# Context attention and the second routing in one stage, a reordered last stage, and loops of four in a Trainium2 kernel

## The chip, the cores and the metric

The kernel runs on one core of a Trainium2 chip. The metric is the time of one execution on the device, in microseconds (us); the median of three runs of the kernel before is 1858.67 us (1856.76 to 1860.1). The engines are PE (TensorE), DVE (VectorE), ACT (ScalarE), POOL (GpSimd) and SP (SyncE, which here only issues DMA transfers). Each runs its own stream of instructions in order, and the streams wait for each other through semaphores. PE's clock has two levels, 1.2 and 2.4 GHz; the profile shows the granted clock of a stretch as a share of 2.4 GHz.

## The reference

8192 tokens of 128 numbers pass four layers. Each layer adds an attention and then a feed-forward, both on normalised input:

```
x = x + L0_xattn(layernorm(x), ctx)         # gated cross attention
x = x + L0_ffn(layernorm(x))                # 7 SwiGLU experts, top 2, and a shared one
x = x + L1_xattn(layernorm(x), ctx, ctx)    # sigmoid attention
x = x + L1_ffn(layernorm(x))                # quantised feed-forward
x = x + L2_xattn(layernorm(x), ctx, ctx)    # softmax(x ctx^T / sqrt(128)) ctx, then W_out and b_out
x = x + L2_ffn(layernorm(x))                # 8 experts, the best one, times its probability
x = x + L3_xattn(layernorm(x), mask, ctx, ctx)  # masked softmax attention, queries projected
x = x + L3_ffn(layernorm(x))                # 16 experts, the best one's scale and bias
```

Layer 2's expert is the argmax of a softmax over 8 logits; its output is relu(t W1 + b1) W2 + b2, times the probability. Layer 3's expert gives `flat * scales[top] + biases[top]`.

## The kernel before

The tokens stay in SBUF as `x_sb`, in 16 blocks (`NB`) of 512 tokens; a block has 4 tiles (`TB`) of 128 tokens. The stages follow each other, each with one stream per engine, and each walks over the 16 blocks. Tensors carry the letter of their stage: a is gated attention, f routes and i runs layer 0's experts, b is sigmoid attention, h the quantised feed-forward, c the context attention of layer 2, g routes and j runs its experts, d is layer 3. The order of the work within a stage is the order in which each engine's `step` function is written; nothing schedules it later.

Stage c (line 819, with `projects_queries` false): DVE makes the norm (statistics, L106; mean and variance, L112; the normalised block, L151) with POOL's power between them (L122); PE turns the block (L158), ACT copies it (L975), PE makes the scores (L896, L899), DVE the negative maximum (`c_nmax`, L1018), ACT the exponentials (L964), DVE the inverse of their sum and the product (L1024, L1026), PE turns them (L907), multiplies with the context (L921) and with `W_out` (L930), DVE adds bias and result to x (L1036, L1038). One marker `c_nmax` is written in each step.

Stage g (`route_best`, line 2365): DVE makes the norm of the finished block in rows (L217) with POOL's power for two blocks at a time (L209); PE turns it (L224) and makes the logits (L2411), DVE finds the best expert (L2462 to L2477, marker `g_nmax`, L2469), ACT its probability (L2433), PE and DVE the row of each token in the expert's list (L1648 to L1674), and POOL scatters the four tiles to memory (L1684). At its start SP loads the expert weights of layer 2 (L2386); ACT and DVE split them (L2446, L2505) in the loop. At its end DVE makes the tables of the tiles (L1718 to L1742). Stage j (line 2515) then reads the rows back.

Stage d (line 1170) is unrolled, 20 steps with the blocks shifted against each other: step s takes block s through the scores, block s−1 through the attention, block s−2 through the norm of the feed-forward, block s−3 through the choice of the expert and block s−4 through the result. DVE adds the expert's result of layer 2 to block s+3 (`add_returned`, L1424), which SP loads from memory in the order load of returned rows (L1759), loads of the context (L1203, L1204), store of a finished block (L1212). The store waits for DVE's `finish` (L1500). ACT's exponentials (L1344) write one buffer, which PE's `turn_prob` (L1266) reads.

Stage i (`run_swiglu`) runs 70 tiles of 256 tokens: PE makes gate and up in two halves (L2252), turns the next tile's rows (L2240), reads the expert's number into a register (L2257) and multiplies with that expert's down matrix (L2263). PE and DVE walk in loops whose body has two tiles (`run_pairs`, line 240), ACT in loops of four (`run_ring`, line 262). At the end of stage h DVE's last residual (L2979) stands behind the norm of stage c's first block (`follow`).

Of the kernel before, what the change touches and what calls it, by code (L numbers as in the profile page):

```python
# [261 lines left out]
def run_ring(eng, step, n, ring):  # L262

    for j in range(ring):
        step(j, j, 0)
    with eng.Fori(1, n // ring) as h:
        for q in range(ring):
            step(h * ring + q, q, h)
    for j in range(n - n % ring, n):
        step(j, j % ring, j // ring)  # L270

# [547 lines left out]
def phase_context_attention(nc, res, sem, name, projects_queries):  # L819
    ph = Phase(nc, name)  # L820
    ln, ahead = (Norm(nc, ph, sem, res), None) if projects_queries else (res.early["c"], res.early["g"])
    returned = Returned(nc, ph, sem, res, res.routed2) if projects_queries else None
    ctxT = ph.sb("ctxT", [P, 2, BLK])
    ctx = ph.sb("ctx", [P, 2, TB, D])
    mask = ph.sb("mask", [2, 2, BLK])
    xT, qT = ph.sb("xT", [P, BLK]), ph.sb("qT", [P, BLK])
    prob, probT, attT = ph.sb("prob", [P, TB, P]), ph.sb("probT", [P, BLK]), ph.sb("attT", [P, BLK])
    nmax, total, inv = (ph.sb(n, [P, TB]) for n in ("nmax", "total", "inv"))
    outb = ph.sb("outb", [P, TB, D])
    bank_t, bank_q, bank_s0, bank_s1, bank_p, bank_a, bank_o = (ph.ps(f"bank{i}") for i in range(7))  # L830
    bank_s = [bank_s0, bank_s1]
    ctx_in, ctxT_in = ([sem(f"{name}_{n}{p}") for p in range(2)] for n in ("ctx_in", "ctxT_in"))
    xT_ps, xT_done, q_ps, q_done = (sem(f"{name}_{n}") for n in ("xT_ps", "xT_done", "q_ps", "q_done"))
    score_ps, nmax_done, exp_done = (sem(f"{name}_{n}") for n in ("score_ps", "nmax_done", "exp_done"))
    inv_done, prob_done, probT_ps, probT_done = (sem(f"{name}_{n}") for n in ("inv_done", "prob_done", "probT_ps", "probT_done"))
    att_ps, att_done, out_ps, outb_done, x_done = (sem(f"{name}_{n}") for n in ("att_ps", "att_done", "out_ps", "outb_done", "x_done"))
    scale = float(D) ** -0.5
    context_used = out_ps if projects_queries else att_ps
    lag = 1 if projects_queries else 2
    ctxT_dmas = 2 if projects_queries else 1  # L840
    with nc.Block() as block:
        @block.sync
        def _(sp):
            def load(i, p):
                after(sp, context_used, i - 1)
                waits_end(sp, res)
                sp.dma_start(ctx[:, p, :, :], res.ctx_dram[:, tiles(i), :]).then_inc(ctx_in[p], 16)

            def load_transposed(i, p):
                after(sp, score_ps, i - 1)  # L850
                waits_end(sp, res)
                sp.dma_start(ctxT[:, p, :], res.ctxT_dram[:, bass.ds(i * BLK, BLK)]).then_inc(ctxT_in[p], 16)
                if projects_queries:
                    sp.dma_start(mask[:, p, :], res.mask_dram[:, bass.ds(i * BLK, BLK)]).then_inc(ctxT_in[p], 16)

            def step(s, q, h):
                p = q % 2
                if peeled(s) + 2 < NB:
                    if returned:
                        returned.load(sp, s + 2, (q + 2) % 4)  # L860
                    load_transposed(s + 2, p)
                load(s, p)

            for i in range(2):
                if returned:
                    returned.load(sp, i, i)
                load_transposed(i, i)
            run_fours(sp, step, NB)

        @block.gpsimd  # L870
        def _(pool):
            if returned:
                ln.powers(pool)
            else:
                ln.later_powers(pool)
            ahead.first_powers(pool)

        @block.tensor
        def _(pe):
            def queries_transposed(i, p):  # L880
                after(pe, xT_done if projects_queries else q_done, i)
                ln.transpose(pe, i, p, bank_t, xT_ps)

            def queries(i):
                if projects_queries:
                    pe.wait_ge(xT_done, i + 1)
                    after(pe, q_done, i)
                    pe.matmul(bank_q[:, :], res.w_q3[:, :], xT[:, :], start=True, stop=True).then_inc(q_ps, 1)

            def scores(i, p, h):  # L890
                pe.wait_ge(ctxT_in[p], ctxT_dmas * slot(i, h, p))
                after(pe, exp_done, i - 1)
                if projects_queries:
# [4 lines left out]
                for t in range(TB):  # L898
                    op = pe.matmul(bank_s[p][:, bass.ts(t, P)], qT[:, bass.ts(t, P)], ctxT[:, p, bass.ts(t, P)],  # L899
                                   start=False, stop=True, skip_group_check=True)  # L900
# [174 lines left out]

# [2183 lines left out]
```

## Time and profile before

| | us |
|---|---|
| median of three runs | 1858.67 |
| profiled execution | 1857.85 |
| its span on the engines | 1856.0 |
| DVE busy in the span | 1237.2 (67%) |
| PE busy in the span | 1425.4 (77%) |
| ACT busy in the span | 853.7 (46%) |
| POOL busy in the span | 779.9 (42%) |
| mean granted clock | 0.841 |

Times in a row are microseconds from the start of the span unless marked ns. An engine's busy time is that of its instructions; issuing a DMA or waiting is not busy. A matmul's record overlaps the next one's. A square bracket behind a row says how long the engine stood idle before it and what ended that. SPq is SP's queue of DMA issues; its rows say how long the issue took, not the transfer.

### The profile page before, as it was taken

The page shows a single profiled execution, that of the slowest core. Times are in us where ns is not written, and L with a number is a line of the kernel's source. Part 1 is how long each engine was busy: PE and PEld are TensorE (multiplying, and loading weights), DVE is VectorE, ACT ScalarE, POOL GpSimd, SP SyncE. Part 2 cuts the span into 40 slices and gives each one's busy share as a digit, 9 for nine tenths or more (in the row PEclk, how much of TensorE's full clock was granted, in tenths as well). Part 3 has the DMA queues.
Part 4 walks back from the last instruction along what each step waited for, and adds up shares of the span by engine and source line. Part 5 has one row for each costly group of instructions (what it writes and reads, how often), then busy time and mean ns, then how long its engine had stood idle before and what let it go on. Part 6 is the DMA issues. An engine that isn't in the chain of part 4 may idle for free. (4 is left out here: it accounts for less than half of the span.)

```text
span 1856.0 us, 36693 instructions
## 1 busy us (share of the span) xinstructions
PE 1425.4 (77%) x9246; PEld 1168.5 (63%) x9247; DVE 1237.2 (67%) x4353; ACT 853.7 (46%) x2159; POOL 779.9 (42%) x896
## 2 busy tenths in 40 slices
PE   4999978998899999995965556478542886578886
PEld 3888857776899999993642333367432665355554
DVE  3888877776455555547977888778775554446655
ACT  2777733332344444331327888645222232446553
POOL 1222136766244444441129999511465566111110
PEclk9999989999899999997985666589555999668785
DMA  6111001113211111113410000022211222212210
GB/s 227 41 40 40 17 17 43 43 42 82 75 51 53 51 53 51 50 47 114 127 34 1 1 0 0 6 89 87 102 36 58 70 74 61 81 57 75 69 58 29
DMA packets 95265, 104.40 MB, mean 56 GB/s; under 512 B 12756, under 2 KB 70758, under 8 KB 94280
## 3 DMA queue, kind: packets, MB, share of 16 engines
q1 hardware_dynamic: 78512, 67.66, 12.6%
q0 software_dynamic: 12928, 26.67, 4.1%
q10 hardware_dynamic: 3736, 9.07, 1.4%
q8 instruction: 33, 0.54, 0.1%
q14 instruction: 56, 0.46, 0.1%
HBM read 69.73 MB, written 33.62 MB: 56 GB/s over the span
## 5 line engine op out<-in xcount | busy, mean ns | idle before, releaser
L2201 POOL DMA_INDIRECT routed_back<-i_result,i_dest x140 | 136.3, 974 | 216.0 <-ACT i_result L2298 192.6
L2333 DVE TENSOR_TENSOR norm_rows<-norm_rows,i_bank_u 128x512 f32<-128x512 f32 x140 | 96.3, 688 | 159.7 <-ACT norm_rows L2289 159.7
L1684 POOL DMA_INDIRECT routed_rows_in<-norm_rows,f_row_slot x128 | 127.2, 993 | 66.8 <-issue 66.8
L2263 PE MATMUL i_bank_y<-down_sb,norm_rows 128*128 x1120 | 140.0, 279 | 2.1 <-issue 0.7
L2263 PEld LDWEIGHTS i_bank_y<-down_sb,norm_rows 128*128 128x128 f32 x1120 | 130.3, 192 | 9.9 <-issue 9.4
L2289 ACT ACTIVATE norm_rows<-i_bank_g 128x512 f32<-128x512 f32 x140 | 83.7, 598 | 113.7 <-PE i_bank_u L2252 113.7
L1149 POOL TENSOR_TENSOR d_ln_rstd<-d_ln_var,minus_half 128x8 f32<-128x8 f32 (+1 forms) x20 | 28.3, 1416 | 219.6 <-DVE d_ln_var L1141 208.0
L2252 PE MATMUL i_bank_g<-i_x_hi,i_mine 128*128 128x256 f32 x560 | 113.8, 296 | 2.5 <-DVE i_x_lo L2321 2.5
L2252 PE MATMUL i_bank_u<-i_x_hi,i_mine 128*128 128x256 f32 x560 | 107.7, 285 | 0.0
L1933 ACT ACTIVATE f_silu<-f_bank_g 128x512 f32<-128x512 f32 x64 | 38.2, 597 | 125.3 <-PE f_bank_u L1870 120.1
L2328 DVE CAST i_mine<-f_parts 128x2048 fp32r x70 | 85.7, 1225 | 9.3 <-PEq L1828 9.1
L2298 ACT ACTIVATE i_result<-i_bank_y,i_dest 128x128 f32<-128x128 f32 x140 | 43.8, 364 | 100.2 <-PE i_bank_y L2263 100.2
L2104 POOL DMA_INDIRECT routed_back<-j_result,j_dest x72 | 70.4, 978 | 45.4 <-DVE j_result L2610 18.8
L2252 PEld LDWEIGHTS i_bank_g<-i_x_hi,i_mine 128*128 128x128 f32 x560 | 87.2, 193 | 3.2 <-DVE i_x_lo L2321 3.1
L2252 PEld LDWEIGHTS i_bank_u<-i_x_hi,i_mine 128*128 128x128 f32 x560 | 88.2, 194 | 0.0
L122 POOL TENSOR_TENSOR a_ln_rstd<-a_ln_var,minus_half 128x4 f32<-128x4 f32 x16 | 16.1, 1009 | 155.8 <-DVE a_ln_var L116 155.8
L2252 PE MATMUL i_bank_u<-i_x_lo,i_mine 128*128 128x256 f32 x280 | 79.8, 285 | 0.0
L2252 PE MATMUL i_bank_g<-i_x_lo,i_mine 128*128 128x256 f32 x280 | 79.7, 285 | 0.0
L1684 POOL DMA_INDIRECT routed_rows_in<-norm_rows,g_row_slot x64 | 62.3, 973 | 40.0 <-DVE g_row_slot L1674 25.1
L2796 PE MATMUL h_bank_h<-h_ident,h_u 128*128 128x128 f16 x256 | 31.4, 300 | 62.0 <-ACT h_u L2851 58.9
L1880 PE MATMUL f_bank_y<-down_sb,f_hid 128*128 128x128 f32 x512 | 71.3, 283 | 7.9 <-DVE f_hid L2016 7.7
L1880 PEld LDWEIGHTS f_bank_y<-down_sb,f_hid 128*128 128x128 f32 x512 | 63.8, 191 | 18.0 <-DVE f_hid L2016 15.3
(414 smaller groups left out, 4548.4 us busy)
## 6 DMA issues: line engine op xcount, KB each, us to landing
i_rows<-routed_rows_in SPq DMA_DIRECT2D x70, 130.0 KB
b_returned_y<-routed_back SPq DMA_DIRECT2D x32, 256.0 KB, 3.5
j_rows<-routed_rows_in SPq DMA_DIRECT2D x72, 64.5 KB
x_sb<-in_x SPq DMA_DIRECT2D x16, 256.0 KB, 2.7
a_ctxT<-in_ctxT SPq DMA_DIRECT2D x16, 256.0 KB, 2.7
b_ctxT<-in_ctxT SPq DMA_DIRECT2D x16, 256.0 KB
c_ctxT<-in_ctxT SPq DMA_DIRECT2D x16, 256.0 KB, 2.7
c_ctx<-in_ctx SPq DMA_DIRECT2D x16, 256.0 KB, 2.8
```

The source lines that it names most:

```text
L1684: pool.indirect_dma_start(out=self.r.rows_in, out_offset=bass.IndirectOffsetOnAxis(ap=index, axis=0), in_=rows[:, c, p, t, :], in_offset=N ...
L1880: op = pe.matmul(bank_y[:, bass.ts(t, P)], hid[:, c % 2, bass.ts(t, P)], down[:, SH, c, :], start=(c == 0 and t == 0), stop=(c == CH - 1), ...
L1933: act.activation(silu[:, c % 2, :], bank_g[c % 2][:, :], ACT.Silu).then_inc(silu_done, 1)
L2104: pool.indirect_dma_start(out=self.r.back, out_offset=bass.IndirectOffsetOnAxis(ap=self.dest[:, e:e + 1], axis=0), in_=self.result[:, q, : ...
L2201: pool.indirect_dma_start(out=routed.back, out_offset=bass.IndirectOffsetOnAxis(ap=dest[:, q, a, 0:1], axis=0), in_=result[:, q % 2, a, :] ...
L2252: op = pe.matmul(bank[k][:, bass.ts(a, WIDE)], mine[:, p, w, bass.ts(c, P)], x[:, p, :], start=(term == 0), stop=(term == 2))
L2263: op = pe.matmul(bank_y[p][:, bass.ts(a, D)], hid[:, p, c // 2, c % 2, bass.ts(a, P)], down[:, bass.ds(e, 1), c, :].rearrange("p a d -> p ...
L2289: act.activation(silu[:, k, :, :], bank_g[k][:, :].rearrange("p (a n) -> p a n", a=2), ACT.Silu).then_inc(silu_done, 1)
L2298: op = act.activation(result[:, p, a, :], bank_y[p][:, bass.ts(a, D)], ACT.Copy, scale=share[:, q, a, 1:2])
L2328: dve.tensor_copy(mine[:, p, :, :], parts[:, bass.ds(e, 1), :, :].rearrange("p e k n -> p (e k) n")).then_inc(mine_done, 1)
L2333: dve.tensor_tensor(hid[:, p, k, :, :], silu[:, k, :, :], bank_u[k][:, :].rearrange("p (a n) -> p a n", a=2), ALU.mult)\
L2796: op = pe.transpose(bank_h[k][:, t, c, :], low_half(u[:, p, 2 * k + t, bass.ts(c, P)]), ident16[:, :])
```

## The change

1. Stages c and g become one unrolled stage, `attend_and_route`, of 22 steps (s from −2 to 19). Step s takes block s through the scores, s−1 through the attention, s−2 through the residual, s−3 through norm and logits, s−4 through placing and scattering. The class `JointNorm` of stage d is used in it: DVE makes statistics of two blocks, POOL one power for both, ACT writes both normalised blocks. ACT's exponentials have two buffers, and their sum is applied in DVE's residual instead of in a product of its own. POOL adds `b_out` to x, last in its step. The weights are loaded behind the first three context loads. In stage h `follow` goes, so that the norm of the first block is written by ACT in the new stage.
2. Stage d keeps its instructions, but PE, ACT and DVE run them in another order, and its exponentials have two buffers.
3. In stage i, PE and DVE use loops of four tiles, and PE's register load stands between the two halves of gate and up.

```diff
+    def power(self, pool, s):
+        c = self.columns(s)
+        pool.wait_ge(self.var_done, s + 4)
+        after(pool, self.front_done, at_most(s + 3))
+        after(pool, self.back_done, at_most(s - self.behind))
+        pool.tensor_tensor(self.rstd[:, c], self.var[:, c], self.res.minus_half[:, c], ALU.pow).then_inc(self.rstd_done, 1)
...
         def _(sp):
...
+            load_transposed(0, 0)
+            load_transposed(1, 1)
+            load(0, 0)
             for dst, src in ((w1_raw[:, :, :], res.dram["w1_2"]), (w2[:, :, :, :], res.dram["w2_2"]),
...
+            run_steps(step, 0, NB - 1)
...
+            def add_bias(i):
+                pool.wait_ge(ln.front_done, i + 1)
+                xb = res.x[:, tiles(i), :]
+                pool.tensor_tensor(xb, xb, b_out, ALU.add).then_inc(shifted, 1)
+
             def step(s, q, h):
...
+                if -3 < s < NB + 2:
+                    ln.power(pool, s)
+                if s == 4:
+                    dp.blank_rows(pool)
+                if 4 <= s:
+                    dp.scatter(pool, s - 4, q, rows)
+                if 0 <= s + 1 < NB:
+                    add_bias(s + 1)
...
         def _(pe):
...
+                if 2 <= s < NB + 2:
+                    project(s - 2)
+                if 1 <= s <= NB:
+                    turn_prob(s - 1, (q + 1) % 2)
+                if 3 <= s:
+                    turn_back(s - 3, (q + 1) % 4)
+                    route(s - 3)
+                if 1 <= s <= NB:
+                    attend(s - 1, (q + 1) % 2, h * 2 + (q - 1) // 2)
+                if 0 <= s + 1 < NB:
+                    scores(s + 1, (q + 1) % 2, h * 2 + (q + 1) // 2)
+                if 0 <= s + 2 < NB:
+                    turn_front(s + 2)
+                if 3 <= s:
+                    dp.ranks(pe, s - 3, bank_k)
...
+            def residual(i, q):
+                dve.wait_ge(out_ps, i + 1)
+                dve.wait_ge(shifted, i + 1)
+                dve.wait_ge(inv_done, i + 1)
+                for t in range(TB):
...
+                    op = dve.scalar_tensor_tensor(out=xt, in0=bank_o[:, bass.ts(t, P)], scalar=inv[:, q, t:t + 1], in1=xt,
+                                                  op0=ALU.mult, op1=ALU.add)
```

Stage d, ACT's exponentials, and stage i, PE:

```diff
-            def exponentials(i):
+            def exponentials(i, p):
                 act.wait_ge(nmax_done, i + 1)
-                after(act, probT_ps, i)
+                after(act, probT_ps, i - 1)
...
-            def step(j, p, h):
+            def step(j, q, h):
+                p = q % 2
                 gate_up(j, p, 0)
+                if behind(j, 1):
+                    read_expert(j - 1, 1 - p)
                 gate_up(j, p, 1)
...
-            run_pairs(pe, step, n)
+            run_ring(pe, step, n, 4)
```

POOL's order in the routing before, the end of stage g's loop body (`g_ln_rstd` is the power for two blocks, `routed_rows_in` the scatter of one):

```order
L55 REGISTER_ALU
L209 TENSOR_TENSOR g_ln_rstd<-g_ln_var,minus_half 128x8
L1678 REGISTER_ALU
L1684 DMA routed_rows_in<-norm_rows,g_row_slot 76032x129 x4
L1678 REGISTER_ALU
L1684 DMA routed_rows_in<-norm_rows,g_row_slot 76032x129 x4
L255 REGISTER_ALU
L255 COMPARE_AND_BRANCH
```

POOL's order in one step of the joint stage of the changed kernel (`c_ln_rstd` is the power for two norms, `routed_rows_in` the scatter of a block, `x_sb` the bias):

```order
L340 TENSOR_TENSOR c_ln_rstd<-c_ln_var,minus_half 128x8
L342 TENSOR_TENSOR c_ln_shift<-c_ln_moments,c_ln_rstd 128x8
L344 TENSOR_SCALAR c_ln_shift<-c_ln_shift 128x8
L1451 DMA routed_rows_in<-norm_rows,c_row_slot 76032x129 x4
L2199 TENSOR_TENSOR x_sb<-x_sb,rows_sb 128x512
```

A step of POOL now holds a whole power for two norms, four scatters and an addition of 128 x 512.

DVE's order in stage d before, from the end of one step into the next:

```order
L1494 TENSOR_TENSOR d_scaled<-d_scaled,d_bank_e 128x256 x2
L1500 TENSOR_TENSOR d_result<-d_scaled,x_sb 128x512
L1418 TENSOR_REDUCE d_nmax<-d_bank_s 128x4
L1445 TENSOR_SCALAR d_glog<-d_bank_r,rows_sb 128x4
L1447 TENSOR_TENSOR d_scored<-d_bank_r,rows_sb 128x64
L1424 SCALAR_TENSOR_TENSOR x_sb<-d_returned_y,routed_share,x_sb 128x128 x4
L1431 RECIPROCAL d_inv<-d_total 128x4
L1452 TENSOR_SCALAR d_sgate<-d_thg 128x4
```

The same place in the changed kernel (`d_result` is finish, `d_returned_y` is read by `add_returned`, `d_nmax` is the maximum):

```order
L1245 TENSOR_TENSOR d_scaled<-d_scaled,d_bank_e 128x256 x2
L1182 RECIPROCAL d_inv<-d_total 128x4
L1251 TENSOR_TENSOR d_result<-d_scaled,x_sb 128x512
L1175 SCALAR_TENSOR_TENSOR x_sb<-d_returned_y,routed_share,x_sb 128x128 x4
L1196 TENSOR_SCALAR d_glog<-d_bank_r,rows_sb 128x4
L1198 TENSOR_TENSOR d_scored<-d_bank_r,rows_sb 128x64
L1169 TENSOR_REDUCE d_nmax<-d_bank_s 128x4
L1203 TENSOR_SCALAR d_sgate<-d_thg 128x4
```

Finish and `add_returned` now stand next to each other, and the maximum has moved behind three other instructions.

## Rows read from the trace of the kernel before

**Rows 1.** Windows: busy PE, PEld, DVE, ACT, POOL; clock; DMA share; GB/s

```profile
1210.00:1302.00 92.00, 72.02 (x486) 61.05 (x484) 76.31 (x274) 49.59 (x174) 14.77 (x15) 0.91 0.28 86
1313.00:1420.00 107.00, 50.04 (x351) 43.03 (x351) 76.43 (x536) 31.87 (x151) 67.60 (x65) 0.50 0.20 71
1711.00:1725.00 14.00, 10.83 (x54) 7.71 (x54) 9.04 (x51) 9.32 (x29) 2.11 (x3) 0.88 0.24 77
1580.90:1856.00 275.10, 208.45 (x864) 141.69 (x864) 147.99 (x806) 142.57 (x385) 37.31 (x60) 0.72 0.20 62
```

**Rows 2.** By tile, the step markers: ns least, median, most; first and last start

```profile
L1018 DVE TENSOR_REDUCE c_nmax<-c_bank x16: 681/684/692, 1209.8 to 1298.0; 128x4 f32<-128x512 f32 x16
L2469 DVE TENSOR_SCALAR g_nmax<-g_top x16: 169/170/361, 1315.0 to 1418.8; 128x4 f32<-128x4 f32 x16
L1418 DVE TENSOR_REDUCE d_nmax<-d_bank_s x16: 681/684/692, 1597.8 to 1807.5; 128x4 f32<-128x512 f32 x16
```

**Rows 3.** Timeline, first and last of attention and routing: start, us, [idle before]

```profile
1204.33 1.09 PE L158 MATMUL c_bank<-ident_sb,norm_rows 128*128 128x128 f32 x4 [5.96 <-PEq L3195]
1427.73 0.96 POOL L1684 DMA_INDIRECT routed_rows_in<-norm_rows,g_row_slot  x1 [0.30 <-issue]
```

**Rows 4.** Timeline of POOL, a power pair and a scatter

```profile
1704.54 1.67 POOL L1149 TENSOR_TENSOR d_ln_rstd<-d_ln_var,minus_half 128x8 f32<-128x8 f32 x1 [11.26 <-DVE d_ln_var L1141]
1706.57 0.24 POOL L1153 TENSOR_SCALAR d_ln_shift<-d_ln_shift 128x8 f32<-128x8 f32 x1
1364.13 0.95 POOL L1684 DMA_INDIRECT routed_rows_in<-norm_rows,g_row_slot  x1 [0.31 <-issue]
```

**Rows 5.** Groups by line and form: busy us, mean ns of one, idle before

```profile
L2736 POOL TENSOR_TENSOR h_y<-h_y,rows_sb 128x512 f32<-128x512 f32 x16 | 20.2, 1265 | 1.3
L1165 ACT ACTIVATE d_xhat<-x_sb,d_ln_shift,d_ln_rstd 128x128 f32<-128x128 f32 x64 | 26.4, 497 | 6.9 <-POOL d_ln_shift L1153 6.9
```

**Rows 6.** Timeline of DVE, the rows' norm of one block in the routing

```profile
1362.02 1.12 DVE L217 TENSOR_SCALAR norm_rows<-x_sb,g_ln_moments,g_ln_rstd 128x128 f32 x4
```

**Rows 7.** Timeline of PE, one projection at either level of the clock

```profile
1235.32 1.06 PE L930 MATMUL c_bank<-w_out_sb,c_attT 128*128 128x128 f32 x8
1302.87 2.00 PE L930 MATMUL c_bank<-w_out_sb,c_attT 128*128 128x128 f32 x8
```

**Rows 8.** DMA issues: KB, median us to landing

```profile
g_b<-in_b SPq DMA_DIRECT2D x1, 512.0 KB, 11.0
```

**Rows 9.** Timeline, the end of the quantised feed-forward

```profile
1196.19 2.19 PE L2805 MATMUL h_bank_o<-h_w2q,h_hT 128*128 128x128 bf16 x16
1201.27 1.13 DVE L2979 SCALAR_TENSOR_TENSOR x_sb<-h_bank_o,h_f_slot,x_sb 128x128 f32<-128x128 f32 x4
```

**Rows 10.** Timeline of the last stage, from one step to the next

```profile
1705.14 0.69 DVE L1500 TENSOR_TENSOR d_result<-d_scaled,x_sb 128x512 f32<-128x512 f32 x1
1705.86 0.34 SPq L1212 DMA_DIRECT2D out_dram<-d_result  x1
1706.31 0.38 SPq L1759 DMA_DIRECT2D d_returned_y<-routed_back  x1
1709.11 1.14 DVE L1424 SCALAR_TENSOR_TENSOR x_sb<-d_returned_y,routed_share,x_sb 128x128 f32<-128x128 f32 x4 [0.27 <-DMA d_returned_y<-routed_back]
1709.93 0.37 ACT L1344 ACTIVATE d_prob<-d_bank_s,d_nmax 128x128 f32<-128x128 f32 x1 [1.99 <-issue]
```

**Rows 11.** Timeline of PE in the first routed experts' loop

```profile
734.36 0.38 PE L2240 MATMUL i_bank_t<-ident_sb,i_rows 128*128 128x128 f32 x2
734.72 2.05 PE L2263 MATMUL i_bank_y<-down_sb,norm_rows 128*128 x16
739.48 0.38 PE L2240 MATMUL i_bank_t<-ident_sb,i_rows 128*128 128x128 f32 x2
744.44 0.38 PE L2240 MATMUL i_bank_t<-ident_sb,i_rows 128*128 128x128 f32 x2
```

**Rows 12.** By line, the bias addition of the quantised feed-forward on DVE

```profile
L2984 DVE TENSOR_TENSOR x_sb<-x_sb,rows_sb x16: 691/1344/1631, 1009.1 to 1202.4; 128x512 f32<-128x512 f32 x8, 128x512 f32 x8
```

More of the change, by code:

```diff
@@ L2422, in _, with exponentials @@
+                if 0 <= s + 2 < NB:
+                    turn_front(s + 2)
+                if 3 <= s:
+                    dp.ranks(pe, s - 3, bank_k)
+            run_steps(step, -2, NB + 3)
         @block.scalar
         def _(act):
-            def turned(i):
+            def exponentials(i, p):
+                act.wait_ge(nmax_done, i + 1)
+                after(act, probT_ps, i - 1)
+                after(act, inv_done, i)
+                for t in range(TB):
+                    op = act.activation(prob[:, p, t, :], bank_s[:, bass.ts(t, P)], ACT.Exp, bias=nmax[:, t:t + 1], accum_out=total[:, t:t + 1])
+                op.then_inc(exp_done, 1)
@@ new lines, in expert_exponentials, with split @@
+                op.then_inc(exps_done, 1)
+            def split(e):
+                act.wait_ge(w_in, 64)
+                act.activation(w1_hi[:, e, :], w1_raw[:, e, :], ACT.Copy).then_inc(split_hi, 1)
+            def step(s, q, h):
+                if 3 <= s:
+                    after(act, eT_ps, s - 6)
+                    ln.normalise(act, s, s - 3, TB, rows[:, 0, (q + 1) % 4, :, 0:D], dp.scattered[(q + 1) % 4], dp.scatters() * ((s - 3) // 4))
+                if 0 <= s < NB:
+                    exponentials(s, q % 2)
+                if 3 <= s:
+                    turned_back(s - 3)
+                if 1 <= s <= NB:
+                    turned_prob(s - 1)
+                if 0 <= s + 2 < NB:
+                    ln.normalise(act, s, s + 2, 0, xhat, xT_ps, s + 2)
+                if 0 <= s - 6 < E2:
+                    split(s - 6)
+                if 3 <= s:
+                    expert_exponentials(s - 3)
+                if 1 <= s <= NB:
+                    attention(s - 1)
+                if 0 <= s + 2 < NB:
+                    query(s + 2)
+                if s == NB - 1:
@@ new lines, in step @@
+            def step(s, q, h):
+                attending, routing, placing = 0 <= s < NB, 3 <= s < NB + 3, 4 <= s
+                if attending:
+                    maximum(s)
+                if placing:
+                    share(s - 4)
+                    dp.place_rows(dve, s - 4, bank_k)
+                    dp.place_picked(dve, s - 4)
+                if 2 <= s < NB + 2:
+                    residual(s - 2, (q + 2) % 4)
+                if placing:
+                    dp.place_sum(dve, s - 4)
+                if 2 <= s < NB + 2:
+                    dve.wait_ge(x_done, s - 1)
+                if s > -3:
+                    ln.statistics(dve, s)
+                if placing:
+                    dp.place_index(dve, s - 4, q)
+                if s > -3:
+                    ln.aggregate(dve, s)
+                    ln.variance(dve, s)
+                if s == NB + 3:
@@ L2507, in _ @@
+                if 0 <= s - 7 < E2:
+                    split(s - 7)
+                if routing:
+                    first_index(s - 3)
+                    choose(s - 3)
+                if attending:
+                    inverses(s, q)
+                if 2 <= s < NB + 2:
+                    dp.mark(dve, s - 2, (q + 2) % 4, (s - 2) // 4, rows)
             dp.setup(dve)
-            dp.mark(dve, 0, 0, 0, rows)
-            dp.mark(dve, 1, 1, 0, rows)
-            ln.statistics(dve, 2, 1)
@@ L2511, in _ @@
-            run_fours(dve, step, NB)
+            run_steps(step, -2, NB + 4)
     ph.close()
```

651 lines of the change are left out of this document (244 added, 407 removed).

## The prediction

> **What bounds the kernel now.** I first read the windows by stage [rows 1], then the marker that each stage writes once a block [rows 2], which gives the length of a step, and then single rows of the timeline for what stands in a step. The reader is to see in [rows 1] that the two stages before the last are limited by different things. In context attention (1210 to 1302) PE is busy 72.02 of 92 us and DVE 76.31, while POOL has 14.77. In the routing behind it (1313 to 1420) POOL is busy 67.60 of 107, DVE 76.43, while PE has 50.04 at a granted clock of 0.50, the lower of its two levels, and ACT 31.87. No engine is full in either, since within a stage the engines hand each block on. The steps come from the markers [rows 2]: (1298.0 − 1209.8)/15 = 5.88 us in attention, (1418.8 − 1315.0)/15 = 6.92 in routing, (1807.5 − 1597.8)/15 = 13.98 in the last stage. The stretch that the joint stage replaces runs from 1204.33 to the end of the last scatter, 1427.73 + 0.96 = 1428.69 [rows 3]: 224.4 us. What follows the scatter (the rows have to come back from memory) is the same before and after.
>
> The sum is made against the profiled execution, 1857.85 us (span 1856.0 and 1.85 around it), 0.8 under the median of the runs shown.
>
> **The joint stage.** For each engine, the busy time of a step is that of the two old stages, less what goes and with what comes:
>
> - POOL: one power for both norms with what follows it, 1704.54 to 1706.57 + 0.24 = 2.27 us [rows 4]; four scatters of 0.95 with 0.31 of issue between them [rows 4], 5.04; the bias addition, 1.27 (the same shape in the quantised feed-forward [rows 5]). Sum 8.6.
> - ACT: 49.59/92 × 5.88 = 3.17 and 31.87/107 × 6.92 = 2.06 [rows 1, 2], and two norms of a block, 26.4/16 = 1.65 each [rows 5]. Sum 8.5.
> - DVE: 76.31/92 × 5.88 = 4.88 and 76.43/107 × 6.92 = 4.94, less two norms of 1.12 [rows 6]: 7.6 at most, since the product of the exponentials leaves too.
> - PE: 72.02/92 × 5.88 = 4.6 at clock 0.91 and 50.04/107 × 6.92 = 3.24 at 0.50. One projection takes 1.06 us at the upper and 2.00 at the lower level [rows 7], a factor of 1.89, so 4.6 (18% of the time at the lower level) is 4.0 at the upper, 3.24 is 1.7, and the whole 5.7 at the upper level and 10.7 at the lower. At the kernel's mean of 0.84, a third of the time at the lower, it is 7.3.
>
> So POOL has the longest floor, with ACT beside it. The old steps were longer than their busiest engine by 5.88/4.88 = 1.20 and 6.92/4.94 = 1.40. I take 1.15, just under the lower of them, because the second buffer of the exponentials and the shifted blocks loosen the hand-overs: 8.6 × 1.15 = 9.9 us. The ends are 8.6, each hand-over hidden, and 8.6 × 1.40 = 12.1.
>
> There are 22 steps. From the first instruction to the first maximum 1209.8 − 1204.33 = 5.5 us as now. Steps 0 to 2 have no routing yet: 3 × 5.88 = 17.6. Steps 3 to 15 hold everything: 13 × 9.9 = 128.7. Steps 16 to 18 have no attention scores: 3 × 6.92 = 20.8. For the last placing and the tables I take 7.0, of the 9.9 us that now lie between the last marker and the end of the last scatter [rows 2, 3], as about 3 of them fall into step 18. One thing is added: the weights of the experts are now issued on SP's queue behind the first three context loads, and the last of the four landed 11.0 us after its issue [rows 8]. Issued by about 1207, they hold back the third block's transposed context until about 1219, while its scores could begin a step after the first maximum, at 1215.7; I take 3.0. The sum is 182.6 instead of 224.4: **−42**. With 8.6 it is −58, with 12.1 −13.
>
> Ahead of it, the last residual of the quantised feed-forward (1201.27) waited behind the next stage's norm, though PE had its bank ready at 1196.19 + 2.19 = 1198.38 [rows 9]: −2.9, and +1.65 for ACT's first norm, which nothing hides then: **−1.2**.
>
> **The last stage.** In 1711 to 1725, at clock 0.88, PE is busy 10.83/14 × 13.98 = 10.8 us of a step, ACT 9.3 and DVE 9.0 [rows 1, 2]. ACT waits 1.99 us ahead of its exponentials at 1709.93 [rows 10], for the single buffer to be turned; the second buffer takes this out of the chain. What comes late next is in the order of DVE. Finish, store, load of returned rows and `add_returned` hang on one another through SP's queue: finish ends at 1705.83, the store is issued at 1705.86, the load behind it at 1706.31, and `add_returned` starts at 1709.11 on its arrival [rows 10]. That is 3.28 us, in which DVE now does the maximum and the scores of the router. In the changed order `add_returned` follows finish at once, and the other instructions of DVE queue behind it. So wherever a step adds a returned block and the step before has stored one (steps 5 to 12, 8 intervals) DVE's own 9.0 and the hole of 3.28 add up to 12.3; with a little of other waits I take 12.6. The other 7 of the 15 intervals go at PE's 10.8. 8 × 12.6 + 7 × 10.8 = 176.4 instead of 209.7: **−33**. Without the hole, 15 × 10.8, it is −48; if the 8 stay at 14.0, −22.
>
> **The first experts' loop.** PE walks in pairs: from 734.36 to 739.48 are 5.12 us, to 744.44 4.96 [rows 11]. In the longer step 0.36 us lie between turning the rows and the down matrix, where the register load stands. Half as many loop passes and an earlier load should take off 0.16 us in most of the 35 longer steps: **−5**. If all excess goes, −10; if the load holds PE between the halves in each of 70 steps by 0.16, +11.
>
> Sum: −42 − 1 − 33 − 5 = −81, so 1777 us.
>
> **A rule against the change.** DVE's bias addition, 0.691 us at its fastest, took 1.344 in the middle and 1.631 at most [rows 12], in the stage in which POOL adds the same shape [rows 5]: one lost nearly the time of the other. The joint stage puts POOL's addition and power beside DVE in each step. The Trainium skill, "SBUF — State Buffer", section "SBUF: two separate sides", says that DVE and GpSimd share a pair of ports as an exclusive lock, which a DVE operation wants in a two-port mode or with two SBUF inputs, and that the loser blocks for the whole instruction; the row agrees. DVE's statistics and its sums with a PSUM bank would, by that section, not want it, so I don't put it into the forecast.
>
> **Rivals.**
>
> 1. *Everything hands on in time.* Joint steps at POOL's 8.6 and last steps at PE's 10.8: −58 − 1 − 48 − 10 = −117, 1741 us. For it: the unrolled order has two buffers and spare steps between the hand-overs. Against it: no stage of now reaches its busiest engine's time. 15%.
> 2. *DVE loses POOL's time.* In each full joint step DVE's 7.6 grow by the power's and the addition's 2.27 + 1.27 to 11.1, and with few hand-overs hidden to 11.7: 13 × 1.8 = 23 more, sum −58, 1800 us. For it: [rows 12]. Against it: most of DVE's operations there have one SBUF input. 10%.
> 3. *The hole stays as dear as the wait that it replaces*, 14.0 in 8 steps (−22), and the joint step is 12.1 (−13), the loop gives nothing: with the −1, −36, 1822 us. For it: the old ratio of 1.40 in routing. Against it: the order of the new stage puts each consumer a step later. 13%.
> 4. *Slower: PE stays at 1.2 GHz through both stages*, as it does in the routing now (0.50 [rows 1]). The joint step is then 10.7 × 1.15 = 12.3: 13 × 2.4 = 31 more, so −11. In the last stage PE was busy 208.45/16 = 13.0 us a block at clock 0.72, which is 8.7 at the upper and 16.4 at the lower level: 15 × 16.4 = 246 instead of 210, +36. With −1 and −5 the sum is +19, 1877 us. It decides once the last stage's clock stays under about 0.6. Against it: attention now holds 0.91 with PE busy 78%, and the joint step keeps PE busier than the routing did. 5%.
>
> **How the numbers follow.** The forecast has 57%; its own range, 9.3 to 10.6 in the joint step and 12.0 to 13.2 in the last, is 1765 to 1791. The range for 8 in 10 takes in rival 1 and rivals 2 and 3: 1738 to 1824. A measurement of this kernel can tell 0.2%, 3.7 us, from no change; rivals 1 to 3 and the forecast are all faster by more than that, and rival 4 slower; between 3 and 4 lies a little: faster 94%, same 2%, slower 4%.
>
> **What would show it.** Right: joint steps of 9 to 10.6 us, with POOL and ACT busy over 80% of them and the routing's low clock gone; in the last stage steps near 12.6 with DVE idle about 3 us ahead of `add_returned`, released by the load, and steps near 10.8 once nothing is loaded. Wrong: joint steps over 11 us with DVE's small operations stretched beside POOL's (rival 2), steps whose clock is 0.50 (rival 4), last steps of equal length with and without the load, a longer experts' loop, or a head of the joint stage that waits for the third block's context by much more than 3 us.

## The result and the profile after

| | before | after |
|---|---|---|
| median | 1859.38 us (4 runs, 1856.76 to 1862.1) | 1755.63 us (4 runs, 1751.14 to 1761.11) |
| profiled execution | 1857.85 us | 1752.79 us |
| its span | 1856.0 us | 1751.0 us |
| mean granted clock | 0.841 | 0.871 |

The ratio of the changed kernel's time to the time before is 0.9443 (95% interval 0.9409 to 0.9477): faster, by about 104 us, where 82 were forecast (1777 against a median of 1858.67). That is inside the range of 1738 to 1824, but below the forecast's own narrower range of 1765 to 1791.

The two spans, cut at the same places of the program, show where the 105 us lie:

| stretch | before, us | after, us | difference | forecast |
|---|---|---|---|---|
| first experts' loop, first to last turning of rows | 354.3 | 347.1 | −7.2 | −5 |
| from there to the first instruction of attention | 380.6 | 377.7 | −2.9 | −1 |
| attention and routing, to the end of the last scatter | 224.4 | 177.3 | −47.1 | −42 |
| rows back from memory, second experts | 152.2 | 153.4 | +1.2 | 0 |
| last stage, to its first maximum | 16.9 | 16.3 | −0.6 | 0 |
| last stage, first to last maximum | 209.7 | 173.0 | −36.7 | −33 |
| last stage, behind the last maximum | 48.5 | 36.7 | −11.8 | 0 |

First the markers of a block's step by tile, as in [rows 2] (nanoseconds least, median and most, first and last start). In the changed kernel c_nmax is the maximum of attention, c_ntop that of the routing.

```profile
L2365 DVE TENSOR_REDUCE c_nmax<-c_bank_s x16: 691/692/692, 1199.9 to 1333.3; 128x4 f32<-128x512 f32 x16
L2396 DVE TENSOR_SCALAR c_ntop<-c_top x16: 170/171/971, 1227.9 to 1363.2; 128x4 f32<-128x4 f32 x16
L1169 DVE TENSOR_REDUCE d_nmax<-d_bank_s x16: 681/682/692, 1541.3 to 1714.3; 128x4 f32<-128x512 f32 x16
```

Attention and routing now have one step between them: (1333.3 − 1199.9)/15 = 8.9 us on average, against 5.88 and 6.92 one after the other. The last stage's step is (1714.3 − 1541.3)/15 = 11.5 us, against 13.98.

The windows of the changed kernel, with the columns of [rows 1]: the middle of the joint stage, one step of the last stage, the whole of the last stage.

```profile
1250.00:1320.00 70.00, 55.41 (x425) 47.33 (x426) 61.59 (x351) 61.66 (x225) 55.36 (x63) 0.88 0.29 86
1631.50:1644.00 12.50, 10.02 (x54) 6.29 (x54) 8.99 (x51) 8.83 (x26) 2.11 (x3) 0.91 0.27 84
1524.98:1751.00 226.02, 182.01 (x864) 125.77 (x864) 148.03 (x806) 141.50 (x385) 37.59 (x60) 0.78 0.24 76
```

In the joint stage four engines are busy between 79% and 88% of the time: ACT 61.66 of 70 us, DVE 61.59, PE 55.41, POOL 55.36. The routing's clock of 0.50 is gone; it is 0.88. POOL's busy share is not the largest, but its records leave out the 0.30 us of issue between scatters. This shows only in its timeline.

The timeline of POOL over one step, with one row of DVE in it (start, us, engine):

```profile
1260.41 1.09 POOL L1451 DMA_INDIRECT routed_rows_in<-norm_rows,c_row_slot  x1 [0.53 <-issue]
1264.33 0.96 POOL L1451 DMA_INDIRECT routed_rows_in<-norm_rows,c_row_slot  x1 [0.30 <-issue]
1265.10 1.54 DVE L332 TENSOR_SCALAR c_ln_var<-c_ln_moments 128x8 f32<-128x8 f32 x1
1265.31 1.28 POOL L2199 TENSOR_TENSOR x_sb<-x_sb,rows_sb 128x512 f32<-128x512 f32 x1
1266.72 1.67 POOL L340 TENSOR_TENSOR c_ln_rstd<-c_ln_var,minus_half 128x8 f32<-128x8 f32 x1
1268.76 0.24 POOL L344 TENSOR_SCALAR c_ln_shift<-c_ln_shift 128x8 f32<-128x8 f32 x1
1269.53 1.09 POOL L1451 DMA_INDIRECT routed_rows_in<-norm_rows,c_row_slot  x1 [0.53 <-issue]
```

From the first scatter of one block (1260.41) to that of the next (1269.53) POOL goes through four scatters, bias, power, shift and scatter again; the only holes are 0.3 us between scatters and 0.5 ahead of the first. That is 9.12 us. The marker's steps there are 9.0 to 9.9. The fifth row is of use later: DVE's write of the variance, 8 numbers a partition, took 1.54 us and ended as POOL's addition ended.

The ends of the joint stage, as in [rows 3 and 9]: the last residual of the feed-forward on DVE, the first norm of the new stage on ACT, the last scatter on POOL.

```profile
1191.22 1.13 DVE L2930 SCALAR_TENSOR_TENSOR x_sb<-h_bank_o,h_f_slot,x_sb 128x128 f32<-128x128 f32 x4 [1.14 <-PE h_bank_o L2756]
1194.26 1.65 ACT L356 ACTIVATE c_xhat<-x_sb,c_ln_shift,c_ln_rstd 128x128 f32<-128x128 f32 x4 [4.17 <-PEq L3143]
1370.59 0.96 POOL L1451 DMA_INDIRECT routed_rows_in<-norm_rows,c_row_slot  x1 [0.30 <-issue]
```

The residual now follows PE's bank ([1.14 <-PE h_bank_o]) and no longer the next stage's norm. The stage runs from 1194.26 to 1370.59 + 0.96 = 1371.55.

The hole that the prediction spoke of in the last stage, as in [rows 10]: finish, store, load of the returned rows, addition.

```profile
1638.37 0.69 DVE L1251 TENSOR_TENSOR d_result<-d_scaled,x_sb 128x512 f32<-128x512 f32 x1
1639.09 0.34 SPq L959 DMA_DIRECT2D out_dram<-d_result  x1
1639.55 0.38 SPq L1526 DMA_DIRECT2D d_returned_y<-routed_back  x1
1642.44 0.88 DVE L1175 SCALAR_TENSOR_TENSOR x_sb<-d_returned_y,routed_share,x_sb 128x128 f32<-128x128 f32 x3 [3.38 <-DMA d_returned_y<-routed_back]
```

From the end of finish (1639.06) to the addition are 3.38 us in which DVE does nothing. By line, all that DVE waited for this load in the stage (us, times); before the change it was 3.3 us in 5 waits:

```profile
  DMA d_returned_y<-routed_back: 32.9, 11
```

### The profile page after: what moved, and what is told of

It reads as the page before. It is cut to its first block and busy times, and to the rows that moved or that the text cites. A ratio compares the mean times of both kernels' runs of the same rounds, so it can differ in the third digit from the quotient of the medians.

```text
span 1751.0 us, 36211 instructions
## 1 busy us (share of the span) xinstructions
PE 1387.3 (79%) x9237; PEld 1149.6 (66%) x9247; DVE 1197.7 (68%) x4238; ACT 899.0 (51%) x2287; POOL 809.9 (46%) x951
## 5 line engine op out<-in xcount | busy, mean ns | idle before, releaser
L2019 PEld LDWEIGHTS i_bank_g<-i_x_hi,i_mine 128*128 128x128 f32 x560 | 87.1, 193 | 3.5 <-DVE i_x_lo L2094 3.1
L1451 POOL DMA_INDIRECT routed_rows_in<-norm_rows,c_row_slot x64 | 63.1, 985 | 23.1 <-issue 21.6
```

The lines of the kernel that those rows point to most:

```text
L1451: pool.indirect_dma_start(out=self.r.rows_in, out_offset=bass.IndirectOffsetOnAxis(ap=index, axis=0), in_=rows[:, c, p, t, :], in_offset=N ...
L2019: op = pe.matmul(bank[k][:, bass.ts(a, WIDE)], mine[:, p, w, bass.ts(c, P)], x[:, p, :], start=(term == 0), stop=(term == 2))
```

## The experiments

The theory behind the runs was that the three parts of the change work independently, each where its instructions are; that the last stage's step is made of DVE's own work and the hole; and that POOL's own work paces the joint step. The rivals were a gain that one part gets through another's effect on the clock, a transfer that bounds the last stage anyway, and DVE's lost time beside POOL.

**Each part alone.**

```diff
# joint_only: the kernel before with the joint stage of the changed one; in the last stage only this call is adapted
-    ln, returned = JointNorm(nc, ph, sem, res), Returned(nc, ph, sem, res, res.routed2)
+    ln, returned = JointNorm(nc, ph, sem, res, 1), Returned(nc, ph, sem, res, res.routed2)
# last_only, loop_only: the kernel before with phase_masked_attention_and_affine, or run_swiglu, of the changed one
```

> The kernel before with the joint stage alone; the last stage and the first experts' loop are as before. Theory (the parts are independent): the old stages' stretch shrinks from 224.4 to 177.3 us and the end of the feed-forward ahead of it by 2.9, so about 50 us less than before, 1808 us; the last stage stays at 275. Rival (the parts lean on one another, through the clock that a stage leaves to the next): the gain of this part alone is under 42 or over 58 us, with the last stage's stretch changed by over 5 us.

Measured: 0.9778 of the time before (0.9757 to 0.9799). In its trace the stretch from the last turning of rows to the start of the last stage is 707.4 us, as in the changed kernel (708.4) and 49.8 less than before; the last stage is 277.0, as before (275.1). The profiled execution is 45.5 us faster than the one before, the median 43. Most of the difference to the 50 of its own stretch is 3.3 us more in the first experts' loop, where this kernel has nothing new. The part stands by itself.

> The kernel before with the reordered last stage alone. Theory (independent): 49 us less, 1809 us: 37 of it between the first and the last maximum (173 instead of 210) and 12 behind the last one (37 instead of 48.5). Rival (part of the 49 comes from the joint stage, which leaves PE at a higher clock): under 42.

Measured: 0.9733 (0.9713 to 0.9754), a median 51 us less than that of the kernel before beside it. Its last stage takes 222.1 us, with 36.6 behind the last maximum. The markers by tile:

```profile
L1422 DVE TENSOR_REDUCE d_nmax<-d_bank_s x16: 679/680/692, 1604.9 to 1772.4; 128x4 f32<-128x512 f32 x16
```

That is 167.5 us between first and last maximum, and the same 12 us less behind the last as in the changed kernel. It doesn't need the joint stage for either: the rival falls.

> The kernel before with the first experts' loops of four and the earlier register load alone. Theory: 7 us less, 1851 us, all of it in the loop, and nothing elsewhere. Rival: under 3 us in the median, since the profiled runs differ by as much as that by chance.

Measured: 0.9912 (0.9886 to 0.9938), a median 16.6 us less than that of the kernel before beside it. The loop's stretch is 345.7 us, 8.6 less than before, and the profiled execution is 8.7 us faster than the one before. So the timed runs gain more than the 7 us that were expected and than the trace shows; where the rest lies is not shown.

By their own stretches the three parts give 50, 53 and 9 us, about 111 in all, against 105 together; by the ratios they take off 2.2%, 2.7% and 0.9%, 5.8% in all, against 5.6% together. They add up, within what two traces of one kernel differ by.

**What in the loop does it.** The change had put two things together, half as many passes and the place of the register load.

```diff
# fours_only: the changed kernel
                 gate_up(j, p, 0)
-                if behind(j, 1):
-                    read_expert(j - 1, 1 - p)
                 gate_up(j, p, 1)
...
                 if behind(j, 1):
+                    read_expert(j - 1, 1 - p)
                     down_proj(j - 1, 1 - p)
```

> The changed kernel with PE's register load back in its old place, ahead of the down matrix; the loops of four stay. Theory (half as many passes of the loop make the gain of 7 to 8 us): the loop's stretch stays within 2 us of the changed kernel's 347. Rival (the place of the load makes it): it goes back to 352 to 356.

Measured: 0.9498 (0.9466 to 0.9531). The interval overlaps that of the changed kernel (0.9409 to 0.9477), so the timed runs alone don't tell the two apart, but the loop's stretch is 358.2 us, 11 more than the changed kernel's and even above what the rival expected. PE's timeline of it, as in [rows 11]: turning of the rows, then the down matrix, then the next turnings.

```profile
733.28 0.38 PE L2007 MATMUL i_bank_t<-ident_sb,i_rows 128*128 128x128 f32 x2
738.24 0.38 PE L2007 MATMUL i_bank_t<-ident_sb,i_rows 128*128 128x128 f32 x2
738.74 2.05 PE L2032 MATMUL i_bank_y<-down_sb,norm_rows 128*128 x16
743.49 0.38 PE L2007 MATMUL i_bank_t<-ident_sb,i_rows 128*128 128x128 f32 x2
```

The steps alternate as before the change, 4.96 and 5.25 us, and in every second one the down matrix starts 0.50 us after the turning. With loops of four there should have been one such step in four, had the pass of the loop been its cause. My theory, and half of the prediction's reason, falls. The opposite half, on the kernel before:

```diff
# load_only: the kernel before, loops in pairs
                 gate_up(j, p, 0)
+                if behind(j, 1):
+                    read_expert(j - 1, 1 - p)
                 gate_up(j, p, 1)
```

> The kernel before with PE's register load between the two halves of gate and up, and the loops still in pairs. Theory (after the run with the load in its old place lost the whole gain): the place of the load makes it all, the loop's stretch is 346 to 348 us instead of 354 to 357, and the time 8 us less than before, with no loop of four. Rival (it needs both, the early load and half the passes): 350 or more.

Measured: 0.9937 (0.9905 to 0.9968); the loop's stretch is 346.1 us. PE's timeline, the same rows:

```profile
733.19 0.38 PE L2240 MATMUL i_bank_t<-ident_sb,i_rows 128*128 128x128 f32 x2
738.15 0.38 PE L2240 MATMUL i_bank_t<-ident_sb,i_rows 128*128 128x128 f32 x2
738.36 1.95 PE L2265 MATMUL i_bank_y<-down_sb,norm_rows 128*128 x16
743.10 0.38 PE L2240 MATMUL i_bank_t<-ident_sb,i_rows 128*128 128x128 f32 x2
```

The steps are now 4.95 to 4.97 us, with 0.21 to the down matrix. The place of the load makes the whole gain of this stretch (346.1 us with loops in pairs, 345.7 with loops of four), and loops of four none. Why the load costs something only in every second step these runs don't show.

**The hole in the last stage.** A load that needs nothing of the store stands behind it in SP's queue. Its buffer is one of four and has been free for three steps, so it can be issued a step earlier.

```diff
# early_load: the changed kernel, SP in the last stage
-                if 1 <= s and s + 3 < NB:
-                    returned.load(sp, s + 3, (q + 3) % 4)
+                if s + 4 < NB:
+                    returned.load(sp, s + 4, q)
```

> The changed kernel, with one thing different in the last stage: SP issues the load of the returned rows one step earlier, so that it stands ahead of the store that waits for DVE's finish. Theory (finish, store, load and the addition hang on one another through SP's queue and make a hole of 3.4 us in DVE): the 8 steps of 12.4 to 12.9 us fall to about 10.5, what PE and ACT take, the hole is gone, and the whole is 15 us less than the changed kernel, 1740 us. Rival (DVE waits for the transfer itself, or PE and ACT bound the step at 12.4 anyway): the steps stay above 12 us and the time within 4 us of the changed kernel's 1755.

Measured: 0.9293 (0.9272 to 0.9314), 1734.29 us; the intervals of this ratio and of the changed kernel's are apart. The rows of DVE's waits for the load, the markers, and a window of eight steps:

```profile
  DMA d_returned_y<-routed_back: 2.1, 1
L1169 DVE TENSOR_REDUCE d_nmax<-d_bank_s x16: 672/680/692, 1543.9 to 1690.8; 128x4 f32<-128x512 f32 x16
1600.00:1680.00 80.00, 73.02 (x426) 50.85 (x426) 70.20 (x389) 67.82 (x191) 17.22 (x27) 0.98 0.33 100
```

From 32.9 us the waits have gone to 2.1, and finish and addition follow each other in DVE's timeline without a gap:

```profile
1650.32 0.69 DVE L1251 TENSOR_TENSOR d_result<-d_scaled,x_sb 128x512 f32<-128x512 f32 x1
1650.93 1.16 DVE L1175 SCALAR_TENSOR_TENSOR x_sb<-d_returned_y,routed_share,x_sb 128x128 f32<-128x128 f32 x4
```

The stage is 206.0 us against 226.0 (its end, behind the last maximum, is 4 us longer, at a lower clock), and most steps are 9.93 us against 12.4 to 12.9. Each is 2.5 to 3.0 us shorter, so most of the hole of 3.38 is won: 26 us between first and last maximum (173.0 to 146.9) for 8 × 3.4 = 27 of waits. The steps are also shorter than the 10.5 that I had expected of PE and ACT. The window shows what changed with it: PE is busy 73.02 of 80 us at a granted clock of 0.98, 9.1 us a step, while in the changed kernel's step from 1631.5 to 1644 it was busy 10.02 of 12.5 at 0.91, and the whole stage had 0.78. This is no chance of one trace: from 1600 to 1680 the clock is 0.98 to 1.00 in all five traces with the load moved, and 0.68 to 0.83 in the four traces of the new order with the hole. In the shorter step PE idles less and keeps the upper level. At either level one projection costs 1.06 or 2.00 us [rows 7].

**The second buffer.** The prediction had taken the single buffer's 1.99 us [rows 10] out of the chain.

```diff
# early_one_buffer: early_load, ACT in the last stage (and prob[:, 0, t, :] for prob[:, p, t, :])
-                after(act, probT_ps, i - 1)
+                after(act, probT_ps, i)
```

> The changed kernel with the load of the returned rows one step earlier, as in the run before, and with one buffer again for the exponentials of the last stage, in the changed order. Theory (the single buffer was in the chain of the step before, 1.99 us ahead of the exponentials): the steps of 9.93 us grow to 11 or more, by 15 us in all, 1750 us. Rival (the changed order alone has put the turning of the exponentials far enough ahead, since PE does it first in its step): the steps stay under 10.2, and the time is that with two buffers, 1734.

Measured: 0.9292 (0.9264 to 0.9321), 1731.05 us, not to be told from two buffers (0.9293). Its markers:

```profile
L1169 DVE TENSOR_REDUCE d_nmax<-d_bank_s x16: 673/681/693, 1546.0 to 1695.1; 128x4 f32<-128x512 f32 x16
```

The steps in the middle are the same 9.93. The rival holds: with PE turning the exponentials first in its step the single buffer is free in time, and the second buffer is worth nothing in the last stage, at least with the load moved; the changed kernel itself was not run with one buffer. What is left as the cause of the gain is the order.

**What paces the joint step.**

```diff
# no_bias: the changed kernel without POOL's addition (b_out is left out of the result)
                 if 4 <= s:
                     dp.scatter(pool, s - 4, q, rows)
-                if 0 <= s + 1 < NB:
-                    add_bias(s + 1)
```

> The changed kernel without POOL's addition of b_out in the joint stage (b_out is left out of the result). Theory (POOL's own work paces the full joint step: 9.1 us between two scatters of the same place, nearly without idle time): without its 1.28 us the step of 9.2 falls to what ACT takes, 8.5 to 8.7, so about 7 us less in the 11 or 13 full steps, and 1748 us; DVE's write of the variance, 1.2 us beside POOL's addition, falls back to 0.17. Rival (PE's waits for ACT's copies, 1.2 us a step, pace it): the step stays at 9.0 or more, and the time within 3 us of the changed kernel's. Second rival (DVE's blocked time paces it): the step falls to 8.0 or less.

Measured: 0.9397 (0.9363 to 0.9431), its interval overlaps that of the changed kernel. The trace tells more: markers, the middle of the stage, and DVE's write of the variance.

```profile
L2363 DVE TENSOR_REDUCE c_nmax<-c_bank_s x16: 690/691/692, 1200.1 to 1329.5; 128x4 f32<-128x512 f32 x16
1250.00:1320.00 70.00, 57.72 (x432) 50.42 (x430) 52.97 (x364) 62.39 (x228) 47.39 (x55) 0.85 0.31 88
L332 DVE TENSOR_SCALAR c_ln_var<-c_ln_moments x21: 169/170/183, 1190.1 to 1350.5; 128x8 f32<-128x8 f32 x11, 128x4 f32<-128x4 f32 x10
```

The same line in the changed kernel:

```profile
L332 DVE TENSOR_SCALAR c_ln_var<-c_ln_moments x21: 170/241/1871, 1189.9 to 1353.6; 128x8 f32<-128x8 f32 x11, 128x4 f32<-128x4 f32 x10
```

The ten steps behind the fourth block's take (1329.5 − 1241.0) us instead of (1333.3 − 1240.7), 8.85 instead of 9.25: just above the 8.5 to 8.7 that were expected, under the 9.0 that the rival with PE's waits for ACT's copies needed, and far from 8.0. In the time this gain does not show: in the trace the last stage, which is unchanged, took 7 us longer. The variance is back at 0.17 us from up to 1.87. Two waits of the changed kernel in the same window of 70 us (us in total, times, longest) say what held the step:

```profile
POOL c_ln_rstd L340 <- DVE c_ln_var L332: 1.7, 2, 0.9
ACT c_exps L2323 <- DVE c_ntop L2396: 6.4, 7, 1.2
```

The first, and 0.3 us for the norm, are all that POOL waited for other engines: its stream was full, and so it set the step. Without the addition POOL waits 5.5 us for the variance alone, and the step falls by 0.4, not by 1.28. What holds it then is not shown: ACT is busy 62.39 of 70 us, and the rest goes into waiting for rows that PE turns (7.8 us in six times). The second wait shows that what DVE lost beside POOL reached ACT, as `c_ntop` follows the variance in DVE's stream; without the addition this wait is gone. Taking the addition off POOL gives back both, POOL's time and this wait, so these runs don't part the two. Together they don't bring the step down to 8.0.

If POOL's stream is full, DVE can take the bias, for which it has room.

```diff
# early_bias_dve: early_load, and in the joint stage
-                pool.tensor_tensor(xb, xb, b_out, ALU.add).then_inc(shifted, 1)
+                dve.tensor_tensor(xb, xb, b_out, ALU.add).then_inc(shifted, 1)   # last but one in DVE's step
```

> The changed kernel with the load of the returned rows one step earlier, and with b_out added by DVE (0.69 us for the block) instead of POOL (1.28) in the joint stage. Theory (POOL paces the joint step, and DVE loses about 1.4 us a step beside POOL's addition): POOL falls to 7.9, DVE to 8.0, ACT stays at 8.5, the step goes to 8.6 to 8.8, and the time is 5 us less than with POOL's addition, 1729. Rival (DVE's 0.69 us falls on the path to the maximum): the step grows to 9.5 or more, 1738 or more.

Measured: 0.9291 (0.9261 to 0.932), 1728.99 us, by its ratio not to be told from early_load. By its trace the stretch to the last stage is 704.3 us against 709.4. So both were run once more, on one chip:

> The changed kernel with the returned rows loaded one step earlier, once more, to stand beside the next run on one chip: 1732 us.

> The same with b_out added by DVE. Theory (POOL paced the joint step): 4 to 6 us less than the run beside it, as the first trace's stages say (the 10 full steps 87 us instead of 93). Rival (the first trace was a lucky one): within 2 us of it.

Measured: 1732.82 us, ratio 0.9289 (0.9259 to 0.932), and 1727.45 us, 0.9276 (0.9237 to 0.9314). The middle of the joint stage, first with POOL's bias, then with DVE's:

```profile
1250.00:1320.00 70.00, 55.55 (x427) 47.19 (x425) 62.10 (x360) 61.19 (x226) 55.69 (x62) 0.88 0.31 89
```

```profile
1250.00:1320.00 70.00, 57.11 (x454) 50.02 (x454) 58.59 (x382) 64.41 (x240) 49.54 (x58) 0.90 0.32 92
```

With DVE's bias DVE is busy less, 58.59 of 70 us against 62.10, although it does the addition itself, and ACT more, 64.41. Its ten steps take 87.1 us (1242.8 to 1329.9) against 92.6 (1242.0 to 1334.6). The stretch to the last stage is 704.9 against 711.2, so it is 5 us less the first time and 6 the second. The medians differ by 5.4 us in the same sense, and the intervals of the ratios overlap: the traces show the gain in its place twice, the timed runs can't tell it. Both versions beat both kernels, the changed one by 20 us and more.

## Why the prediction was right, and where it was off

*The joint stage, step of 9.9 us.* Right in its mechanism: POOL has the longest floor with ACT beside it, POOL goes through its step nearly without a hole, and the engines keep the clock at 0.88. Both sizes in the term were off, in opposite directions. The floor of 8.6 was too small: the same instructions take the 9.12 us counted above, with 0.53 us of issue ahead of the first scatter and 1.09 for that scatter itself. The factor of 1.15 was too large: the ten steps from 1240.7 to 1333.3 take 9.25 us, hardly more than that floor. Twelve steps (the fourth block's first one of 12.15 us in it) took 113.8 instead of 118.8 us, which makes the 5 us by which the stage was better.

*PE's item* counts the share of time that a mean clock gives as a share of work. By time, 4.6 us at 0.91 are 4.2 at the upper level and not 4.0, and 13.0 at 0.72 are 9.6 at the upper and 18.1 at the lower, not 8.7 and 16.4, so that the slower rival's last stage should have been about +61 instead of +36. Neither number enters the forecast.

*The weights' 3.0 us* were wrong. They took even longer to land than before, but no scores waited for them:

```profile
g_b<-in_b SPq DMA_DIRECT2D x1, 512.0 KB, 12.7
1211.50 1.77 PE L2230 MATMUL c_bank_s<-c_ctxT,c_qT 128*128 128x128 f32 x7
```

The third block's transposed context was held back, as forecast: issued at 1199.92, it took 10.4 us to land where that of the first two blocks took 2.8. But that is 1210.3, and the third block's scores started at 1211.50 without a wait, behind PE's own work. The three steps in which this would show took 19.6 us, 1.0 less than 17.6 and 3.0, so they are longer by other things; the clock was 0.76 to 0.83 there.

*The end of the feed-forward, −1.2.* The residual no longer waits for the norm, and the stretch is 2.9 us shorter. ACT's first norm, +1.65, falls into the new stage's head, which is 5.7 us from its first instruction to the first maximum against 5.4 before: nearly hidden.

*The last stage, the hole.* Right, and shown twice: 3.38 us ahead of the addition in the changed kernel, and 20 us of the stage gone once the load stands ahead of the store. The 8 steps were 12.4 to 16.2 us (mean 13.3 instead of 12.6; six of them 12.4 to 12.9), the other 7 took 9.5 instead of 10.8. The two errors are of opposite sign, and it is in part luck that −36.7 came out beside −33.

*The last stage's second buffer* was named as what takes ACT's wait out of the chain. With the load moved the run with one buffer is as fast, so the buffer isn't it; the new order is what is left.

*Behind the last maximum* the prediction had no term, and 11.8 us came off there, its largest miss. Some 4 of them are the marker's own place in its step. DVE's first instruction on the router's scores of step 15 started 3.9 us behind the last maximum before and starts 0.3 ahead of it now (the kernel before, then the changed one):

```profile
1811.36 0.22 DVE L1445 TENSOR_SCALAR d_glog<-d_bank_r,rows_sb 128x4 f32<-128x4 f32 x1 [3.17 <-PE d_bank_r L1293]
1714.05 0.22 DVE L1196 TENSOR_SCALAR d_glog<-d_bank_r,rows_sb 128x4 f32<-128x4 f32 x1 [1.06 <-PE d_bank_r L1042]
```

So the work ahead of it moved from behind the last maximum to ahead of it, and some 4 us of the 11.8 belong to the 15 steps. From this instruction to the end it is 44.64 us before and 36.95 now. Much of the rest is the clock, as the windows from the last maximum to the end show, of the kernel before, of the changed one (from 0.3 us ahead of it), and of the changed one with the load moved:

```profile
1807.50:1856.00 48.50, 33.69 (x136) 23.41 (x136) 23.90 (x126) 18.16 (x43) 3.39 (x8) 0.61 0.09 33
1714.00:1751.00 37.00, 23.22 (x123) 16.19 (x121) 23.73 (x125) 15.54 (x39) 3.00 (x6) 0.77 0.11 42
1690.84:1731.80 40.96, 28.18 (x120) 20.09 (x118) 23.67 (x124) 15.40 (x38) 3.01 (x6) 0.61 0.09 35
```

The first and the third have the same clock of 0.61 and the two orders: 48.5 against 41.0, so 7.5 us go with the order, 4 of them being the marker's place. The second and the third have the same order: 4.3 us go with 0.77 instead of 0.61. That clock is not the order's doing, as it differs from trace to trace: the second trace of the kernel with the load moved has 0.77 and 36.6 us again, and the old order has 0.73 and 44.7 us in the run with the loop alone. So this part of the miss is luck.

*The first experts' loop, −5.* Right in size within 2.2 us, wrong in half of its reason: the loops of four do nothing, and the load's place does all.

*The rivals.* The slower one needed PE at 1.2 GHz through both stages; the clock was 0.88 and 0.78. The one in which everything hands on in time had the joint step at 8.6 and the last at 10.8; the first was half reached, the second not before the load was moved. The one in which the hole stays as dear as the old wait had 14.0 us in 8 steps, and they took 13.3; its joint step of 12.1 and its loop without a gain did not come. The one in which DVE loses POOL's time rests on a mechanism that is there: DVE's variance took a median of 1.49 us between 1240 and 1335 instead of 0.17. That row agrees with the Trainium skill, "SBUF — State Buffer", section "SBUF: two separate sides", on the exclusive lock of the shared ports. DVE's statistics (276 ns in the median, at most 295) and its sums with a PSUM bank (343, at most 351) took the same with and without POOL's addition, as the prediction had reckoned. The lost time did not bring the step to the rival's 11 us: POOL, which waits for the variance next, had itself just finished. It did reach ACT, with 6.4 us of waiting in 70.

## What to carry to other kernels

Look in a queue of transfers for one that waits for an engine's last instruction: a load behind it is issued late, whatever the load itself needs. Here that was 3.4 us in each of 8 steps, and moving the load one step ahead took 20 us off the stage. When a stage is reordered, price its end as well as its steady step, and look whether the marker that cuts it has moved within the step; here a third of what the end seemed to gain was that, and another third the clock of the trace. When a change holds two edits with one reason, run each alone: here the moved register load made all of a gain that was put down to the loops, and with the load moved a second buffer gave nothing of a gain that was put down to it.

## What was not expected of the hardware

A DVE instruction on 8 numbers a partition took up to 1.87 us instead of 0.17 while POOL added 512 numbers a partition to x, and 0.17 again in the run without the addition. In six of the seven stretched writes DVE's record starts 0.1 to 0.55 us ahead of POOL's, and all end with it; why the write doesn't get through first these traces don't show. A register load directly ahead of the matmul that uses it cost 0.2 to 0.4 us in every second tile of the loop, with loops of two and of four alike, and nothing once it stood half a tile earlier. In the last stage steps without the hole ran at a granted clock of 0.98 instead of 0.77 to 0.92, and 0.50 in one step, so that PE's own time fell along with the 3.4 us of waiting on DVE, from 10.0 us in the step from 1631.5 to 9.1.
